# Dense experts of one layer: weights split once ahead, x split by chunks, gates by top-eight, and products two turns apart

### What is the reference?

```python
def _L2_ffn_ref(x, gate_W, W1, b1, W2, b2, Ws1, bs1, Ws2, bs2, route_scale):
    ...
    scores = jax.nn.sigmoid(x @ gate_W) * route_scale
    topk_scores, topk_idx = jax.lax.top_k(scores, K)
    topk_w = topk_scores / topk_scores.sum(-1, keepdims=True)
    onehot = jax.nn.one_hot(topk_idx, E, dtype=x.dtype)
    gate_full = jnp.einsum('bsk,bske->bse', topk_w, onehot)
    h = jax.nn.gelu(jnp.einsum('bsd,edh->bseh', x, W1) + b1, approximate=False)
    y = jnp.einsum('bseh,ehd->bsed', h, W2) + b2
    expert_out = jnp.einsum('bse,bsed->bsd', gate_full, y)
    shared = jax.nn.gelu(x @ Ws1 + bs1, approximate=False) @ Ws2 + bs2
    return expert_out + shared
```

### What does the change do?

The weights of the experts are loaded while the cross attention runs, split there by ScalarE (high part) and GpSimd (the rest), one group behind each of its first three units, and kept for both chunks. In the experts' stage x is split by four chunks of 512 tokens, two of them ahead of the gates and two behind. The gates come from `max` and `max_index` on the eight scores of a token. The gate rows of the shared expert are set to one by a memset, and the first load of gates leaves them out. TensorE takes the hidden products of two turns ahead of the gates' transposes, and from there the down products run two turns behind the hidden ones. The biases b1 are loaded once, and the output of the first chunk is evacuated between turns of the second. The release of semaphores that stood between the cross attention and the experts stands between the self attention and the cross attention.

```diff
-STAGES = 4
+STAGES = 3
...
+                if experts:
+                    experts.load(sp)
...
+                    if experts and 1 <= g <= split.NG:
+                        experts.lower(pool, g - 1)
...
+                        if experts and h == 0 and g < split.NG:
+                            experts.keep(act, g)
...
+def expert_split(nc, st, dram, NG, per, F):
+
+    NWE = KT * per * F + per * F // P * D
+    hi = sbuf(nc, st, "w_hi", [P, NG, NWE], F32R)
+    lo = sbuf(nc, st, "w_lo", [P, NG, NWE], F32R)
...
+        def load(sp):
+            for e in range(NG):
+                up = raw[:, e, 0:KT * per * F].rearrange("p (k f) -> p k f", k=KT)
+                sp.dma_start(up, dram["W1"][e].rearrange("(k p) f -> p k f", p=P)).then_inc(loaded[e], 16)
+                down = raw[:, e, KT * per * F:].rearrange("p (f n) -> p f n", n=D)
+                sp.dma_start(down, dram["W2"][e].rearrange("(f p) n -> p f n", p=P)).then_inc(loaded[e], 16)
+
+        def keep(act, e):
+            act.wait_ge(loaded[e], 32)
+            act.activation(hi[:, e, :], raw[:, e, :], ACT.Copy).then_inc(s.hi_done, 1)
+
+        def lower(pool, e):
+            pool.wait_ge(s.hi_done, e + 1)
+            pool.tensor_tensor(lo[:, e, :], raw[:, e, :], hi[:, e, :].bitcast(F32), ALU.subtract).then_inc(s.lo_done, 1)
...
+def dense_moe(nc, env, dram, E, topk, split, ahead, opening):
...
+                sp.dma_start(dram["gates"][1:, :], gT[:, :]).then_inc(s.gates_stored, 16)
+                sp.wait_ge(s.gates_stored, 16)
+                for q in range(TURNS // HV):
+                    c, e = divmod(q, NG)
+                    first = 0 if q else 1
+                    if q >= 2:
+                        sp.wait_ge(s.gated, (q - 1) * HV * NF)
+                    sp.dma_start(gate[:, q % 2, first:, :], gates[e, first:, c * CT:(c + 1) * CT].partition_broadcast(P)).then_inc(g_ready[q % 2], 16)
...
+                hidden(0)
+                hidden(1)
+                turn_gates()
+                for m in range(2, TURNS):
+                    hidden(m)
+                    down(m - 2)
+                down(TURNS - 2)
+                down(TURNS - 1)
...
+                keep(0)
+                keep(1)
+                act.activation(sc[:, :, :], logits, ACT.Sigmoid).then_inc(s.acted, 1)
+                keep(2)
+                keep(3)
+                act.wait_ge(s.b1_loaded, 16)
...
+                    if n >= R:
+                        act.wait_ge(s.mul_done, n - R + 1)
+                    act.activation(lift[:, n % R, :], hid_ps[:, n % R, :], ACT.Gelu, bias=b1[:, turn_of(m)[1], f:f + 1]).then_inc(s.act_ready, 1)
...
-                link(dve.tensor_tensor(beats, other, own, ALU.is_equal))
-                link(dve.tensor_tensor(beats, beats, before[:, :, :].unsqueeze(1).broadcast_to([P, NT, E, E]), ALU.mult))
-                link(dve.tensor_reduce(rank[:, :, :], beats, AX.X, ALU.add))
...
+                lower(0)
+                lower(1)
+                dve.wait_ge(s.loaded, 16 * 3)
+                dve.wait_ge(s.acted, 1)
...
+                for t in range(NT):
+                    ins = dve.max(top[:, t, :], sc[:, t, :])
...
+                for t in range(NT):
+                    ins = dve.max_index(topi[:, t, :], top[:, t, :], sc[:, t, :])
...
+                dve.wait_ge(s.turned, 1)
                 dve.tensor_copy(gT[:, :], gT_ps).then_inc(s.kept, 1)
...
+                lower(2)
+                lower(3)
+                for m in range(TURNS):
...
+                    if c and e == 0:
+                        evacuate(c - 1, half)
```

More of the change, by code:

```diff
@@ L2041, in self_attention, with cross_attention @@
         row_norm(nc, env, project, ahead=ahead, masks=masks)
-def cross_attention(nc, env, dram, kind, hd, scale, weights, w_count, mask=None, ahead=None, route=None):
+def cross_attention(nc, env, dram, kind, hd, scale, weights, w_count, mask=None, ahead=None, route=None, split=None):
     G = HD // hd
@@ L2081, in cross_attention @@
             inv = sbuf(nc, inner, "inv", [P, CH // (2 * HD)])
+            experts = split.opened(inner) if split else None
             s = sems(nc, "wo_loaded k_ready k_kept kbd_done v_ready v_kept ones_ready q_ready q_kept max_ready max_done c_loaded "
@@ L2340, in cross_attention, with opened @@
             row_norm(nc, env, turned(env, lambda k, t: o[:, k, t * P:(t + 1) * P]), ahead=ahead, route=route)
-def moe(nc, env, dram, E, F, topk, glu, score, shared, per=1, ahead=None, opening=None):
+def expert_split(nc, st, dram, NG, per, F):
+    NWE = KT * per * F + per * F // P * D
+    hi = sbuf(nc, st, "w_hi", [P, NG, NWE], F32R)
+    lo = sbuf(nc, st, "w_lo", [P, NG, NWE], F32R)
+    def opened(inner):
+        raw = sbuf(nc, inner, "raw", [P, NG, NWE])
+        s = sems(nc, "loaded0 loaded1 loaded2 hi_done lo_done")
+        loaded = (s.loaded0, s.loaded1, s.loaded2)
+        def load(sp):
[10 more added lines that the diff above has]
+            pool.tensor_tensor(lo[:, e, :], raw[:, e, :], hi[:, e, :].bitcast(F32), ALU.subtract).then_inc(s.lo_done, 1)
+        return named(load=staticmethod(load), keep=staticmethod(keep), lower=staticmethod(lower))
+    return named(hi=hi, lo=lo, NG=NG, per=per, F=F, opened=staticmethod(opened))
+def dense_moe(nc, env, dram, E, topk, split, ahead, opening):
+    NG, per, F = split.NG, split.per, split.F
     NF = per * F // P
-    NG = (E + shared) // per
     CT = 1024
     HV = CT // CH
[L2354 to L2358, removed]
+    TURNS = NG * T // CT * HV
+    R = 4
     with ExitStack() as st:
@@ L2368, in moe @@
             sc = sbuf(nc, inner, "sc", [P, NT, E])
[L2369 to L2372, removed]
+            e_id = sbuf(nc, inner, "e_id", [P, E])
+            top = sbuf(nc, inner, "top", [P, NT, 8])
+            topi = sbuf(nc, inner, "topi", [P, NT, 8], U32)
+            idf = sbuf(nc, inner, "idf", [P, NT, topk])
+            eq = sbuf(nc, inner, "eq", [P, NT, topk, E])
+            g = sbuf(nc, inner, "g", [P, NT, topk])
             total = sbuf(nc, inner, "total", [P, NT])
-            raw = sbuf(nc, inner, "raw", [P, 2, NWE])
-            w_hi = sbuf(nc, inner, "w_hi", [P, 2, NWE], F32R)
-            w_lo = sbuf(nc, inner, "w_lo", [P, 2, NWE], F32R)
+            dense = sbuf(nc, inner, "dense", [P, NT, E])
             gate = sbuf(nc, inner, "gate", [P, 2, per, CT])
-            b1 = sbuf(nc, inner, "b1", [P, 2, NF])
-            lift = sbuf(nc, inner, "lift", [P, 4, CH])
+            b1 = sbuf(nc, inner, "b1", [P, NG, NF])
+            lift = sbuf(nc, inner, "lift", [P, R, CH])
             hid_hi = sbuf(nc, inner, "hid_hi", [P, HV, NF, CH], F32R)
             hid_lo = sbuf(nc, inner, "hid_lo", [P, HV, NF, CH], F32R)
[L2383 to L2387, removed]
+            s = sems(nc, "loaded b1_loaded one_set e_set x_hi_ready x_lo_ready chain acted gate_ready turned kept ones_stored gates_stored "
+                         "g_ready0 g_ready1 hid_ready act_ready gated hid_hi_done mul_done y_done evacuated")
+            g_ready = (s.g_ready0, s.g_ready1)
+            hid_ps = psum(nc, inner, "hid_ps", [P, R, CH])
             y_ps = psum(nc, inner, "y_ps", [P, HV, KT, CH])
@@ L2391, in moe @@
             gT_ps = y_ps[0:E].rearrange("e h m n -> e (h m n)")
+            gates = dram["gates"].rearrange("(g e) t -> g e t", e=per)
             block = inner.enter_context(nc.Block())
[L2393 to L2420, removed]
+            def turn_of(m):
+                return m // HV // NG, m // HV % NG, m % HV
@@ L2422, in _, with up_w, down_w, chunk @@
+            def up_w(w, e, k, f):
+                at = k * per * F + f * P
+                return w[:, e, at:at + P]
+            def down_w(w, e, f, m):
+                at = KT * per * F + f * D + m * P
+                return w[:, e, at:at + P]
+            def chunk(tile, j):
+                return tile[:, :, j * CH:(j + 1) * CH]
             @block.sync
             def _(sp):
-                if "route_scale" in dram:
-                    sp.dma_start(rs[:, :], dram["route_scale"].partition_broadcast(P)).then_inc(s.loaded, 16)
@@ L2426, in _ @@
[L2426 to L2452, removed]
@@ new lines, in _ @@
+                sp.dma_start(rs[:, :], dram["route_scale"].partition_broadcast(P)).then_inc(s.loaded, 16)
+                sp.dma_start(b2[:, :], dram["b2"]).then_inc(s.loaded, 16)
+                sp.dma_start(y_bias[:, :], dram["bs2"]).then_inc(s.loaded, 16)
+                sp.dma_start(b1[:, :, :], dram["b1"].rearrange("g p f -> p g f")).then_inc(s.b1_loaded, 16)
+                sp.dma_start(dram["gates"][0].rearrange("(p n) -> p n", p=P), env.ones[:, 0:T // P]).then_inc(s.ones_stored, 16)
@@ L2454, in _ @@
             @block.gpsimd
             def _(pool):
[L2457 to L2477, removed]
+                pool.iota(e_id[:, :], [[1, E]], base=0, channel_multiplier=0, allow_small_or_imprecise_dtypes=True).then_inc(s.e_set, 1)
@@ new lines, in hidden @@
```

(154 more changed lines are left out.)

96 lines of the change are left out of this document (5 added, 91 removed).

### What does the profiler show before the change?

How to read it: one execution, slowest core, us unless ns; L and a number is a source line. 1 busy time by engine, 2 the same in 40 slices (tenths; PEclk the granted TensorE clock), 3 DMA queues, 4 the chain that set the end, 5 groups by cost and what they waited for, 6 DMA issues and landing times. The chain is left out here.

```text
span 2833.2 us, 42937 instructions
## 1 busy us (share of the span) xinstructions
PE 2423.7 (86%) x15832; PEld 1585.6 (56%) x15832; DVE 1433.5 (51%) x3138; ACT 1170.5 (41%) x2059; POOL 654.2 (23%) x843
## 2 busy tenths in 40 slices
PE   2388998998987999969999988579899798499996
PEld 1377754444434699834444443356665443389995
DVE  6725365785454222167888955465445444611114
ACT  5424334555333111126767763311343333434444
POOL 5100132221110033331101001022145410045551
PEclk8669988999988999968999999678999897699998
DMA  5100122220003189741121100032111100379996
GB/s 193 48 0 1 25 50 36 47 46 20 5 2 119 36 318 332 273 110 24 32 38 24 24 9 2 12 101 90 31 24 25 41 2 2 123 253 335 353 352 233
DMA packets 86900, 268.43 MB, mean 95 GB/s; under 512 B 24715, under 2 KB 45571, under 8 KB 70429
## 3 DMA queue, kind: packets, MB, share of 16 engines
q1 hardware_dynamic: 71012, 232.58, 26.4%
q0 software_dynamic: 15680, 33.12, 3.5%
HBM read 211.56 MB, written 23.94 MB: 83 GB/s over the span
## 5 line engine op out<-in xcount | busy, mean ns | idle before, releaser
L1490 DVE TENSOR_REDUCE cmax<-ring 128x1 f32<-128x512 f32 (+3 forms) x896 | 514.8, 626 | 137.2 <-PE ring L1360 74.3
L1475 ACT ACTIVATE prob<-st_ps 128x1024 f32<-128x1024 f32 x448 | 413.3, 933 | 230.2 <-PE st_ps L1352 227.4
L2916 PE MATMUL A<-xbT,w 128*128 128x128 f32 x2512 | 301.6, 276 | 0.8 <-DMA w<-L1f_W_dram 0.5
L2916 PEld LDWEIGHTS A<-xbT,w 128*128 128x128 f32 x2512 | 291.6, 193 | 1.4 <-DMA w<-L1f_W_dram 0.8
L1400 PE MATMUL acc<-prob,v 128*32 128x256 f32 (+2 forms) x3200 | 262.6, 402 | 1.2 <-POOL prob L1293 0.7
L3166 DVE COPY yb<-C 128x256 f32<-128x256 f32 x118 | 50.1, 425 | 284.2 <-PE C L2924 281.3
L2833 POOL DMA_INDIRECT y_rows_dram<-yb,dst x118 | 116.7, 989 | 324.2 <-DVE yb L3166 321.0
L2924 PE MATMUL C<-w,hid 128*128 128x256 f32 x632 | 149.5, 380 | 0.0
L1352 PE MATMUL st_ps<-qst,kst 64*128 64x512 f32 (+3 forms) x560 | 135.7, 482 | 9.5 <-DMA qst<-crow 7.7
L2820 POOL DMA_INDIRECT xb<-x_rows_dram,src x118 | 115.6, 980 | 121.7 <-DVE src L3136 86.4
L1360 PE MATMUL ring<-kst,qst 48*128 48x512 f32 (+3 forms) x560 | 130.5, 399 | 12.6 <-DVE cmax L1490 6.6
(11 more groups left out here) (457 smaller groups left out, 4678.6 us busy)
## 6 DMA issues: line engine op xcount, KB each, us to landing
w<-L3f_W_dram SPq DMA_DIRECT2D x79, 1026.0 KB
w<-L1f_W_dram SPq DMA_DIRECT2D x39, 1536.0 KB
gate<-L2f_gates_dram SPq DMA_DIRECT2D x6, 1536.0 KB, 8.0
room<-y_rows_dram SPq DMA_DIRECT2D x8, 1024.0 KB, 12.0
kst<-parts SPq DMA_DIRECT2D x120, 64.0 KB, 2.4
qst<-parts SPq DMA_DIRECT2D x120, 64.0 KB, 2.4
first<-parts SPq DMA_DIRECT2D x96, 64.0 KB, 2.4
raw<-L2f_W_dram SPq DMA_DIRECT2D x12, 384.0 KB, 8.8
```

Of the source, the lines that this page charges most:

```text
L1475: act.activation(prob[:, step % PROBS, 2 * p:2 * p + 2, 0:n], st_ps[:, p, :, 0:n], ACT.Exp, scale=scale)\
L1490: dve.tensor_reduce(cmax[:, a, t:t + 1, k0 // CH], spot(key)[:, 0:k1 - k0], AX.X, ALU.max)\
L2916: mm = pe.matmul(A[:, j % 2 * 2 + a, f * TB:(f + 1) * TB], up_w(w[:, j % WB], a, k, f), xbT[:, j % 2, k, :], start=(k == 0), stop=(k == KT ...
```

### How long did it take before?

| | |
|---|---|
| time, median of 3 runs | 2824.03 us (2822.56 to 2828.28) |
| profiled execution, its own time | 2834.91 us |
| span of the profile | 2833.2 us |
| TensorE busy | 2423.7 us (86%) |
| VectorE busy | 1433.5 us (51%) |
| ScalarE busy | 1170.5 us (41%) |
| GpSimd busy | 654.2 us (23%) |

### What was predicted before the run?

TensorE was taken to bound the experts' stage, VectorE and TensorE the cross attention. An end 41 us earlier plus 1 us from an evacuation, less 7 us of costs, gave about 35 us net: 2790 us, range 2779 to 2807.

### What happened to the run time?

The edit saved 1.3% of the run time.

The changed kernel takes 2787.49 us (median of 4 runs, 2783.01 to 2789.68) against 2823.39 us (median of 4): 35.9 us less, a ratio of 0.9865 with a 95% interval of 0.985 to 0.9881.

What follows compares the result with a forecast made beforehand.

Steps and rivals of the forecast that it cites:

- The opening: Start of the experts' stage: hidden products from about 1833 us hide the gates; first down product at 1861 us.
- The change of chunk: Boundary between chunks in the experts' stage: TensorE, 9 matmuls in 5.00 us before, no longer drained; no separate saving.
- The products' own time: Experts' stage after first down product: 378 products and bias products 88 us, clock's rise 3 us, end near 1952.
- The cross attention and the cleanup: Costs outside the experts' stage: 4 us for three weight splits in cross attention, 3 us for the moved semaphore cleanup.
- The way to a slower kernel: Experts' stage: TensorE near the lower clock, 432 products taking 171 us, kernel about 2850 us; slower given 0.03.

### Why was the prediction right?

The forecast of 2790 us met 2787.5. The experts' stage lost 36.0 us (162.9 to 126.9), nearly all of the kernel's 35.9, and it is the stage that the forecast named. The main cause is that GpSimd no longer splits weights beside steps of VectorE that TensorE waits for: in the trace of the kernel before this cost about 20 us of the stage, an estimate added up below. The second is that the change of chunk no longer drains TensorE: with the drain alone put back the stage took 10.1 us longer. The forecast had the second and not the first. With the whole order put back, and the weights split once at the start of the stage, the stage took 154.9 us and the kernel 2815.2; 13.6 us of the 28.0 that came back were again VectorE's ranking chain beside GpSimd (22.0 us instead of 8.4).

**The opening: right in size, wrong in its reason.** It was forecast that hidden products would run while the gates were made and so hide them, with the first down product about 31 us after the first split of x. It came at 28.5 us (before: 50.8). But it is not the products ahead that did it: with the gates' transposes put ahead of all products the stage was 3.0 us shorter still (123.9 us; the kernel's 2783.1 us isn't clear of noise), 0.6 us of it up to the first down product and 2.5 behind it. What counts is when the gate rows land in SBUF, 24.7 us after the first split instead of 38.9, and that products can start while the rows are on their way. VectorE's chain from the scaling of the scores to the gates took 14.1 us before, 6.2 after. The instructions for the top eight are not the reason: with the ranking by pairs put back the chain took 8.4 us and the kernel 2788.0 us. The reason is GpSimd, which split weights beside that chain before, as the timeline of the kernel before shows:

```profile
1840.52 3.42 POOL L2474 TENSOR_TENSOR w_lo<-raw,w_hi 128x1536 fp32r<-128x1536 f32 x1
1840.55 4.46 DVE L2587 TENSOR_TENSOR y<-sc 128x1024 f32<-128x1024 f32 x1
1845.05 1.23 DVE L2588 TENSOR_TENSOR y<-y,before 128x1024 f32<-128x1024 f32 x1
1846.31 1.22 DVE L2589 TENSOR_REDUCE rank<-y 128x128 f32<-128x1024 f32 x1
```

The first of these steps takes 4.46 us beside GpSimd, and the same shape 1.23 us once GpSimd is done; with the scaling ahead of it (2.77 us instead of 0.29) that is the 5.7 us by which the ranking chain was longer than 8.4. GpSimd's split of the second group then held up the first down product:

```profile
1872.96 3.12 DVE L2617 TENSOR_TENSOR hid_lo<-lift,hid_hi 128x512 fp32r<-128x512 f32 x1
...
1875.61 3.75 POOL L2474 TENSOR_TENSOR w_lo<-raw,w_hi 128x1536 fp32r<-128x1536 f32 x1
1876.00 3.90 DVE L2613 TENSOR_TENSOR lift<-lift,gate 128x512 f32<-128x512 f32 x1
...
1881.14 0.80 PE L2506 MATMUL y_ps<-hid_hi,w_hi 128*128 128x512 f32 x1 [6.00 <-DVE hid_lo L2617]
```

These two VectorE steps take 0.69 and 0.68 us elsewhere in the stage. TensorE stood still for 6.00 us, and its next 12 products, at the lower clock, cost 2.5 us more. The forecast did not name any of this; it took the weights as merely ready earlier. Splitting the weights at the start of the stage again, once, cost 11.1 us of stage; with the transposes also moved ahead, 5.9 us over the run that moved the transposes alone. The rest of the way to the earlier gate rows is the split of x in chunks (the chain starts 3.7 instead of 7.5 us after the first split) and the way through HBM, from the store's issue to the rows' use or landing, 7.6 instead of 11.2 us.

**The change of chunk: right, but one of its rows was misread.** It was forecast that the boundary would no longer drain TensorE, with no price of its own. Putting only the drain back cost 10.1 us of stage (the kernel's ratio went from 0.9865 to 0.989, about 7 us, within its interval). Two waits of 2.45 and 1.34 us are in that; the rest is the lower clock behind them, where eight bias products take 7.19 us instead of twice 1.98 and the next 14 products 2.9 us more. The forecast also counted TensorE's hole from 1921.7 to 1924.7 in the trace before as the change of chunk. That hole is a wait for VectorE beside GpSimd, shown next; the drain is the 2.45 us ahead of 1934.5.

**GpSimd off the products: not in the sum by name.** Before, GpSimd split each group for each chunk anew. The timeline of the kernel before, ahead of the boundary, shows a cast on VectorE that took 3.62 us instead of 0.43:

```profile
1916.24 3.83 POOL L2474 TENSOR_TENSOR w_lo<-raw,w_hi 128x1536 fp32r<-128x1536 f32 x1
...
1916.75 3.62 DVE L2615 CAST hid_hi<-lift 128x512 fp32r<-128x512 f32 x1
...
1920.40 0.69 DVE L2617 TENSOR_TENSOR hid_lo<-lift,hid_hi 128x512 fp32r<-128x512 f32 x1
...
1924.73 0.80 PE L2506 MATMUL y_ps<-hid_hi,w_hi 128*128 128x512 f32 x1 [3.08 <-DVE hid_lo L2617]
```

TensorE waited 3.08 us for that result, and its next 14 products came 0.43 us apart instead of 0.23, 2.9 us more. With the 5.7, 6.0 and 2.5 us of the opening, GpSimd's splits cost 20.2 us on the way of the stage: an estimate from one trace. The run with the old order and the weights split once points the same way: 8.0 us did not come back, and 13.6 of those that did are GpSimd's too. What else stayed of the change in that run (b1 loaded once, the smaller first load of gates) was not taken apart.

**The products' own time: 7 us too short.** From the first down product on, 88 us and 3 us for the clock were forecast; it took 98.4. The 378 products need 88.2 us at the 0.233 us that they are apart, so the bias products had been left out: three fours of about 2 us, 5.9 us. The lower clock behind the wait for the gates cost 2.5 us there, near the forecast, and 1.4 us are the wait for VectorE's last split.

**The cross attention and the cleanup: too dear by 6 us.** 4 us were set for splitting weights in the cross attention, and it cost 2.2: three VectorE steps beside GpSimd's subtractions took 2.3 to 3.0 us instead of 0.42, 7.0 us more together, and most of that was not on the path. 3 us were set for the moved release of semaphores, and it brought 0.8 (0.5 more ahead of the cross attention, 1.3 less behind). So a gain that was 5 us too large (42 us forecast; 36.0 came in the stage and 1.1 right behind it) and costs that were 6 us too large (7 us forecast, 1.4 came) met near the measured time. That they offset each other is luck.

**The way to a slower kernel** was TensorE staying at the lower clock. It did happen for 12 us, 1849 to 1861, since the changed order lets TensorE run out of products while the gate rows are on their way: ScalarE may be four tiles ahead of VectorE, and VectorE first splits the second half of x. From 1861 the clock was full.

The Trainium skill says in "GPSIMD Engine Reference", section 1, Specifications, that GpSimd's way into SBUF is shared with VectorE, and that VectorE instructions with two SBUF inputs or in a mode with two ports contend with it. The traces agree: with the old order put back, of VectorE's steps beside GpSimd those with two inputs took 3.65 and 3.07 us instead of 1.23, but a reduction of the same tile 1.22 us as ever. A small `tensor_scalar` took 3.40 us instead of 0.23; whether it ran in a mode with two ports no trace shows.

### What carries over to other kernels?

Work given to GpSimd is not free because no engine waits for it: look for VectorE steps of one shape with two durations, and what GpSimd did meanwhile. Here 6 to 14 us of a serial chain were such waits. At a boundary between chunks, price the lower clock behind the waits and not only the waits (3.8 us of 10). And work put ahead of a late input on an engine that keeps its order can run out before that input is there: with the short transposes, which start the trip through HBM, ahead of the long products, the products filled the time of the trip and the stage was 3.0 us shorter, most of it clock.

### What did the runs show of the hardware that was not expected?

Beside three groups of GpSimd splits, the ranking chain of 8.4 us took 22.0 us. A slowed step ended with or shortly after GpSimd's instruction: a `tensor_scalar` of 0.23 us took 3.40 and ended at 1849.78, GpSimd's subtraction at 1849.70.

One stop of TensorE of 4.4 us was followed by 12 us at the lower clock, and with the drain put back a stop of 2.45 us by 13 us (1905 to 1918). With the transposes first it idled 10.5 us ahead of them, they took 3.55 us instead of 1.91, and the granted clock was 0.89 from 1845 to 1850 and 1.00 after; the stage was 3.0 us shorter although the first product came 10.8 us later.
